# Two masked graph-attention layers: scores in key-major order with a lead of 20 chunk pairs, in place of query-major tiles with transposed probabilities

## The chip, the cores and the metric

The program runs on one core of a Trainium2 chip. The metric is device time in microseconds (us), from the start to the end of one execution; medians of several runs are compared. One further execution is profiled, and all rows shown come from it.

## The reference

There are N = 4096 nodes with D = 256 features and a boolean adjacency matrix adj. Layer 0 takes its queries from masked_x and its keys and values from x; layer 1 takes all three from layer 0's result x1.

```python
# layer 0
S = where(adj, (masked_x @ Wlq) @ (x @ Wlk).T / 16, -1e9)        # [4096, 4096]
g = (masked_x @ Wgq) @ (mean(x) @ Wgk).T / 16 ; e = masked_x @ Wes
m = max(rowmax(S), g, e)
den = sum(exp(S - m)) + exp(g - m) + exp(e - m)
res = (exp(S-m) @ (x@Wlv+blv) + exp(g-m)*(mean(x)@Wgv+bgv) + exp(e-m)*(masked_x@Wev+bev)) / den
x1  = layernorm(x + maximum(res, masked_x))
# layer 1
S = where(adj.T, (x1 @ Wq.T) @ (x1 @ Wk.T).T, -1e30)
out = layernorm(x1 + softmax(S) @ (x1 @ Wv.T))
```

All data are float32. TensorE gets its operands in float32r. To keep the precision, each operand is split into a high half (rounded by a copy on ScalarE) and a low half (the difference), and a product is made as high x high + high x low + low x high. "Half" below means one of these two.

## The kernel before, in words

The engines each have their own program, ordered by hand, and semaphores tie them together. A *tile* is 128 queries. The two layers' weight products are folded at the start: one weight matrix turns query rows into vectors that are multiplied with the rows of x themselves, so the keys are the transposed rows of x (`keys_hi`, `keys_lo`, both resident in SBUF for all 4096 rows). The values (`values`) are resident too, high and low half side by side, 512 columns for each of 32 chunks of 128 keys.

**Setup** (`units`, `key_value_unit`): slabs of x are loaded, transposed on PE (L511), split by ACT (`hi`, L703) and DVE (`lo`, L839), and multiplied with the value weights (L480). Layer 1 does the same with x1.

**Main loop** (`steps`): a step works on tile `cur` and on the next tile `nxt`. Scores come out as [query, key] (L575): the 128 queries are the stationary operand, the keys stream as 512 columns, four chunks of 1024 keys per tile. ACT turns the adjacency bytes into an additive mask (L731). DVE adds the mask and takes the row maximum in one instruction (L917). ACT takes the exponential with the negated row maximum as bias, and sums the row as it goes (L746). As the value product needs the keys on the partitions, PE then transposes the probabilities in blocks of 128x128 through PSUM (L587, 32 per tile, 2048 in all), ACT copies out the high half (L703) and DVE the low half (L839), in a ring of three groups of four blocks. The value product takes the high half against 512 columns, both halves of the values (L594), and the low half against the 256 columns of the high values (L596). PE's order interleaves the next tile's scores with the transposes and the value product. Query products (L480) and, in layer 0, edge values run inside the loop, once per two tiles.

After a tile DVE normalizes the sum, adds the global and edge terms, takes the maximum with masked_x, adds x and makes the statistics (L968 to L982); POOL takes the inverse deviation, normalizes and stores (L441 to L453). Layer 0 loads the adjacency row by row (L359), layer 1 by transposing DMAs (L364), all issued by SP.

The lines that the change and the steps of the prediction touch are these of `prob_transposes`, `values_product`, `scores`, `prob_hi`, `prob_lo`, `mask_scores`, `exp_chunk`, `key_value_unit` and the orders in the five `step` functions.

## Time and profile before

| | |
|---|---|
| runs | 3, median 1827.21 us (1826.24 to 1827.29) |
| profiled execution | span 1824.7 us, first to last instruction; its device time is not listed apart |
| instructions | 30401 |
| matmuls | 10448, each with its weight load |
| DMA | 72.6 MB, 40 GB/s over the span |
| granted TensorE clock | 0.999 of full speed (2.4 GHz) |

The page's busy times say how long each engine worked. Matmuls overlap in the array, so the mean duration of one is longer than its distance from the next; the distance is read from the chain of waits, where a run of n matmuls has one time. "Idle before" is the time an engine stood still ahead of a group, with what ended it.

### The profile page before, as it was taken

The numbers are of one execution on the slowest core, as the hardware profiler recorded it, in microseconds if no ns is written. First come the engines' busy times: TensorE is split into PE (matmuls) and PEld (weight loads), VectorE is DVE, ScalarE is ACT, GpSimd is POOL, SyncE is SP. The second block draws the span as 40 slices with busy tenths as digits, with TensorE's granted clock in tenths as the row PEclk, the third lists the DMA queues.
The fourth block names the chain that finished last, engine by engine and source line by source line (L and its number), as shares of the span: only waits on it lengthen the run. The fifth ranks groups of instructions, "written<-read, shape, count | busy, mean of one in ns | idle before, by whom it ended". The sixth has DMA issues, their size and how long they took to land.

```text
span 1824.7 us, 30401 instructions
## 1 busy us (share of the span) xinstructions
PE 1810.6 (99%) x10448; PEld 1577.3 (86%) x10448; DVE 975.1 (53%) x1984; ACT 931.9 (51%) x1496; POOL 178.6 (10%) x284
## 2 busy tenths in 40 slices
PE   8999999999999999999999999999999999999998
PEld 7888888888888888888898888888888888888887
DVE  5555555555555555555566444444444454444444
ACT  4545455445455455455366455445544554454453
POOL 1000100100100100101110110110111011001101
PEclk9999999999999999999999999999999999999999
DMA  5201011101011101011132111011111100111100
GB/s 176 76 27 47 29 37 46 46 26 46 29 37 46 46 26 45 29 37 46 39 99 54 35 29 34 15 31 29 34 34 34 29 23 23 29 34 34 34 6 12
DMA packets 105687, 72.63 MB, mean 40 GB/s; under 512 B 71451, under 2 KB 99004, under 8 KB 105660
## 3 DMA queue, kind: packets, MB, share of 16 engines
q1 hardware_dynamic: 102588, 63.89, 12.5%
q0 software_dynamic: 3072, 8.39, 1.2%
q8 instruction: 16, 0.26, 0.1%
q14 instruction: 11, 0.09, 0.0%
HBM read 46.04 MB, written 9.44 MB: 30 GB/s over the span
## 4 chain that ended last, share of the span: by engine, by line
PE 99%; DVE 0%; DMA 0%; ACT 0%; POOL 0%; issue 0%; SPq 0%; POOLq 0%; DVEq 0%
PE ps_scores L575 38%; PE ps_out L594 25%; PE ps_out L596 13%; PE ps_t L587 12%; PE ps_proj L480 4%; PE ps_scores L480 3%; PE ps_proj L594 1%; PE ps_t L511 1%; PE ps_scores L527 1%; PE ps_proj L596 0%; PE ps_proj L541 0%; PE ps_scores L496 0%; DMA raw_Wk<-in_L_gnn_Wk_dram 0%; SPq L329 0%; DVE x_lo L839 0%
## 5 line engine op out<-in xcount | busy, mean ns | idle before, releaser
L594 PE MATMUL ps_out<-values,pt_hi 128*128 128x512 f32 x1984 | 748.3, 413 | 0.0
L575 PE MATMUL ps_scores<-keys_hi,q_split 128*128 128x512 f32 x2048 | 575.7, 393 | 0.0
L596 PE MATMUL ps_out<-values,pt_lo 128*128 128x256 f32 x1984 | 558.3, 281 | 0.0
L731 ACT ACTIVATE mask<-adj 128x1024 bf16<-128x1024 uint8 x256 | 270.1, 1057 | 449.1 <-DVE row_max L917 449.0
L703 ACT ACTIVATE pt_hi<-ps_t 128x512 fp32r<-128x512 f32 x512 | 298.2, 595 | 354.1 <-PE ps_t L587 343.0
L917 DVE CUSTOM_DVE_ANT_0 probs<-ps_scores,mask 128x1024 f32<-128x1024 f32 x256 | 313.5, 1225 | 302.9 <-PE ps_scores L575 299.4
L839 DVE TENSOR_TENSOR pt_lo<-ps_t,pt_hi 128x512 fp32r<-128x512 f32 x512 | 347.4, 689 | 225.8 <-ACT pt_hi L703 220.5
L575 PEld LDWEIGHTS ps_scores<-keys_hi,q_split 128*128 128x128 f32 x2048 | 375.7, 188 | 74.0
L594 PEld LDWEIGHTS ps_out<-values,pt_hi 128*128 128x128 f32 x1984 | 373.5, 188 | 73.1
L596 PEld LDWEIGHTS ps_out<-values,pt_lo 128*128 128x128 f32 x1984 | 377.2, 190 | 0.0
L575 PE MATMUL ps_scores<-keys_lo,q_split 128*128 128x512 f32 x1024 | 315.9, 390 | 0.0
L587 PE MATMUL ps_t<-ident,probs 128*128 128x128 f32 x2048 | 296.5, 272 | 0.0
L746 ACT ACTIVATE probs<-probs,neg_max 128x1024 f32<-128x1024 f32 x256 | 291.9, 1143 | 0.0
L587 PEld LDWEIGHTS ps_t<-ident,probs 128*128 128x128 f32 x2048 | 242.8, 140 | 27.2
L575 PEld LDWEIGHTS ps_scores<-keys_lo,q_split 128*128 128x128 f32 x1024 | 192.2, 188 | 41.2
L441 POOL TENSOR_TENSOR var_eps<-mean_var,eps 128x1 f32<-128x1 f32 x64 | 11.9, 186 | 1529.4 <-DVE mean_var L982 1529.4
L446 POOL TENSOR_SCALAR out_rows<-rows_res,mean_var,rstd 128x256 f32<-128x256 f32 x64 | 78.9, 1232 | 17.0 <-issue 17.0
L968 DVE SCALAR_TENSOR_TENSOR y_tmp<-ps_out,rden,rows_max 128x256 f32<-128x256 f32 x31 | 15.0, 484 | 90.2 <-PE ps_out L596 90.2
L839 DVE TENSOR_TENSOR q_split<-ps_proj,q_split 128x512 fp32r<-128x512 f32 x32 | 22.1, 691 | 63.8 <-ACT q_split L703 63.8
L968 DVE SCALAR_TENSOR_TENSOR y_tmp<-ps_out,rden,y_tmp 128x256 f32<-128x256 f32 x31 | 15.0, 483 | 76.4 <-PE ps_out L596 76.4
L480 PE MATMUL ps_scores<-w_v,x_hi 128*128 128x256 f32 x256 | 52.2, 299 | 1.3 <-DVE x_lo L839 1.3
L746 ACT ACTIVATION_READ_ACCUMULATOR probs<-probs,neg_max 128x1 f32 x256 | 48.5, 190 | 0.0
(111 smaller groups left out, 943.3 us busy)
## 6 DMA issues: line engine op xcount, KB each, us to landing
adj<-in_adj_dram SPq DMA_DIRECT2D x32, 512.0 KB, 4.2
rows_q<-in_L_gnn_masked_x_dram SPq DMA_DIRECT2D x16, 256.0 KB, 2.7
slab<-in_x_dram SPq DMA_DIRECT2D x8, 512.0 KB, 3.4
rows_max<-in_L_gnn_masked_x_dram SPq DMA_DIRECT2D x32, 128.0 KB, 2.1
rows_res<-in_x_dram SPq DMA_DIRECT2D x32, 128.0 KB, 2.1
x_rows<-out_rows POOLq DMA_DIRECT2D x32, 128.0 KB, 2.5
slab<-x_rows SPq DMA_DIRECT2D x8, 512.0 KB, 4.0
rows_max<-x_rows SPq DMA_DIRECT2D x32, 128.0 KB, 2.1
```

What stands on the lines that cost most here:

```text
L446: nc.gpsimd.tensor_scalar(out_rows[:, t.par], rows_res[:, t.par], mean_var[:, t.par, 0:1], rstd[:], ALU.subtract, ALU.mult).then_inc(norme ...
L480: last = nc.tensor.matmul(dst, lhs(i, h), rhs(j, h), start=start and n == 0, stop=stop and n == len(terms) - 1)
L575: last = nc.tensor.matmul(dst[:, b * BANK:(b + 1) * BANK], q_split[:, k, h, t.par * P:(t.par + 1) * P], keys[:, h, col:col + BANK], start= ...
L587: last = nc.tensor.transpose(ps_t[g % 2][:, b * P:(b + 1) * P], probs[:, t.par, col:col + P], ident[:])
L594: nc.tensor.matmul(dst[:], pt_hi[:, g % RING, sl], values[:, j, :], start=j == 0, stop=False, skip_group_check=True)
L596: last = nc.tensor.matmul(dst[:, 0:D], pt_lo[:, g % RING, sl], values[:, j, 0:D], start=False, stop=j == TILES - 1, skip_group_check=True)
L703: return nc.scalar.activation(dst, src, ACT.Copy, **kw)
L731: nc.scalar.activation(mask[:, c], src, ACT.Copy, scale=-MASKED[t.layer], bias=MASKED[t.layer]).then_inc(mask_set, 1)
L746: nc.scalar.activation(chunk, chunk, ACT.Exp, bias=neg_max[:, t.par:t.par + 1], accum_out=sums[:, t.par, c:c + 1]).then_inc(exped, 1)
L839: return nc.vector.tensor_tensor(dst, src, f32(hi_half), ALU.subtract)
L917: nc.vector.tensor_tensor_reduce(out=probs[:, t.par, c * CHUNK:(c + 1) * CHUNK], in0=ps_scores[c % 2][:], in1=mask[:, c], scale=1.0, scala ...
L968: epi_then(t, k, nc.vector.scalar_tensor_tensor(out=y_tmp[:], in0=product[:, 0:D], scalar=r, in1=add, op0=ALU.mult, op1=ALU.add))
```

## The change

The kernel is written anew around another layout, and all its loops are unrolled.

- Scores stand as [key, query]. The stationary operand is a chunk of 128 keys, the moving one 512 queries, a *block*; there are 8 blocks per layer. Two chunks make a *pair*, a step handles one pair, 16 steps make a block, 128 a layer. The probabilities then have the keys on the partitions, and no transposes of them are made.
- The step's products are `values_product(t)` and then `scores(t + 20)`. The scores of the pairs between lie in 20 slots of SBUF (10 MB in all), masked by DVE (two additions of 512 columns). The low halves of the probabilities take the slots' place.
- DVE keeps a running maximum over the pairs of a block, per key lane. At the block's end PE transposes it (4 blocks), DVE reduces it to one number per query and spreads it, and PE transposes it back (4 more), so that PSUM bank `ps_m` holds each query's maximum on all partitions; `shift_scores` subtracts it. ACT's exponential has no bias and sums nothing.
- The sum of a row comes out of the value product: the values have two columns of ones beside them (258 columns). Three matmuls of 258, 256 and 258 columns take the place of one of 512 and one of 256.
- The low half of the probabilities is made by POOL (one subtraction of 128x1024), the high half by ACT.
- Values aren't resident. They are stored to DRAM in setup from two staging buffers (`vstage`), 1 MB per group of 512 keys, and come back in a ring of three pairs (0.53 MB each) that SP loads two steps ahead.
- All query and edge vectors of layer 0 are made in setup and stored to DRAM, as are the queries of layer 1; one block's queries are loaded in the loop. Layer 0 now loads the adjacency with transposing DMAs, layer 1 without.
- The transposes and splits of the first six groups of layer 1's keys stand in the last steps of layer 0. The epilogue works on 512 rows and is spread over steps 0 to 9 (layer 0) or 0 to 4 (layer 1) of the following block; ACT normalizes, SP stores.

The diff, cut to its core:

```diff
--- before.py
+++ after.py
-CHUNK = 1024
-CHUNKS = N // CHUNK
...
+QB = 512
+LEAD = 20
+SLOTS = 20
+EXP_LEAD = 2
+RING = 3
+SBANKS = 3
+W = D + 2
+ROW = 2 * D + 2
...
+        slots = place("slots", [P, SLOTS, 2 * QB], F32)
+        vring = place("vring", [P, RING, 2 * ROW], F32R)
+        probs_hi = place("probs_hi", [P, RING, 2 * QB], F32R)
+        vstage = [place(f"vstage{k}", [P, 4, ROW], F32R, [stage_at + 16 * ROW * k]) for k in range(2)]
...
-            def prob_transposes(t, g):
-                if g % 2 == 0:
-                    pe.wait_ge(exped, t.n * CHUNKS + (g // 2 + 1))
-                for b in range(GROUP):
-                    col = (g * GROUP + b) * P
-                    last = nc.tensor.transpose(ps_t[g % 2][:, b * P:(b + 1) * P], probs[:, t.par, col:col + P],
-                                               ident[:])
-                last.then_inc(pt_mm, 1)
...
+            def load_v(layer, t):
...
+                wait_past(sp, pv_mm, p.g - RING + 1)
+                sp.dma_start(f32(vring[:, p.g % RING]), v_kept[layer][p.i]).then_inc(in_v[p.g % RING], 16)
...
+            def probs_low(p):
+                pool.wait_ge(p_hi, p.g + 1)
+                nc.gpsimd.tensor_tensor(probs_lo[:, p.slot], pair_slot(p), f32(probs_hi[:, p.g % RING]), ALU.subtract
+                                        ).then_inc(p_lo, 1)
...
+            def scores(p):
+                if p.i == 0:
+                    pe.wait_ge(q_lo, p.m + 1)
+                for par in range(2):
+                    n = 2 * p.g + par
+                    c = 2 * p.i + par
+                    wait_past(pe, masked, n - SBANKS + 1)
+                    dst = ps_s[:, n % SBANKS * BANK:(n % SBANKS + 1) * BANK]
+                    last = split_mm(dst, lambda k, h: (keys_hi, keys_lo)[k][:, h, c * P:(c + 1) * P],
+                                    lambda k, h: q_split[:, p.block % 2, k, h])
+                    last.then_inc(s_mm, 1)
...
+            def max_transposes(layer, b):
+                m = BLOCKS * layer + b
+                pe.wait_ge(run_set, m + 1)
+                wait_past(pe, shifted, PAIRS * m)
+                for j in range(QT):
+                    last = nc.tensor.transpose(ps_m[:, j * P:(j + 1) * P], run_one[:, j * P:(j + 1) * P], ident[:])
+                last.then_inc(t1_mm, 1)
+
+            def max_broadcast(layer, b):
+                pe.wait_ge(max_set, BLOCKS * layer + b + 1)
+                for j in range(QT):
+                    last = nc.tensor.transpose(ps_m[:, j * P:(j + 1) * P], max_rows[:, j], ident[:])
+                last.then_inc(t2_mm, 1)
...
+            def values_product(p):
+                pe.wait_ge(in_v[p.g % RING], 16 * (p.g // RING + 1))
+                pe.wait_ge(p_lo, p.g + 1)
...
+                    for j in range(QT):
+                        if first and j % 2 == 0:
+                            wait_past(pe, acc_out, 2 * p.m - 1 + j // 2)
+                        part = slice(par * QB + j * P, par * QB + (j + 1) * P)
+                        hi, lo = probs_hi[:, ring, part], probs_lo[:, p.slot, part]
+                        nc.tensor.matmul(acc[:, j, 0:W], hi, v[:, 0:W], start=first, stop=False, skip_group_check=True)
+                        nc.tensor.matmul(acc[:, j, 0:D], hi, v[:, W:ROW], start=False, stop=False, skip_group_check=True)
+                        last = nc.tensor.matmul(acc[:, j, 0:W], lo, v[:, 0:W], start=False, stop=final,
+                                                skip_group_check=True)
+                last.then_inc(pv_mm, 1)
...
+            def step(layer, t):
+                b = block_at(layer, t, -2)
+                if b is not None:
+                    max_broadcast(layer, b)
+                if Pair(layer, t).real:
+                    values_product(Pair(layer, t))
+                b = block_at(layer, t, -3)
+                if b is not None:
+                    max_transposes(layer, b)
+                if Pair(layer, t + LEAD).real:
+                    scores(Pair(layer, t + LEAD))
+                if layer == 0 and t >= NEXT_KEYS and (t - NEXT_KEYS) % 2 == 0 and (t - NEXT_KEYS) // 2 < EARLY:
+                    key_transposes(1, (t - NEXT_KEYS) // 2)
...
+            for b in range(2, BLOCKS):
+                query_transposes(b)
+                query_products(0, b)
+                edge_products(b - 1)
+            edge_products(BLOCKS - 1)
+            pe.wait_ge(qp_out, BLOCKS)
+            for t in range(-LEAD, STEPS):
+                step(0, t)
+            key_transposes(1, EARLY)
+            for g in range(BLOCKS - 1):
+                value_products(1, g)
+            for b in range(4):
+                query_products(1, b)
+            pe.wait_ge(qp_out, BLOCKS + 4)
+            key_transposes(1, BLOCKS - 1)
+            value_products(1, BLOCKS - 1)
+            for b in range(4, BLOCKS):
+                query_products(1, b)
+            pe.wait_ge(qp_out, 2 * BLOCKS)
+            for t in range(-LEAD, STEPS):
+                step(1, t)
...
+            def values_high(layer, g):
+                act.wait_ge(val_mm, BLOCKS * layer + g + 1)
+                act.wait_ge(stage_ones, 2 * layer + 2)
+                if g >= 2:
+                    act.wait_ge(out_v[g % 2], 16 * (BLOCKS // 2 * layer + g // 2))
+                copy(vstage[g % 2][:, :, 0:D], half_banks(ps_acc, g % 2).rearrange("p (t d) -> p t d", t=4)
+                     ).then_inc(val_hi, 1)
...
+            def exp_pair(p):
+                act.wait_ge(shifted, p.g + 1)
+                nc.scalar.activation(pair_slot(p), pair_slot(p), ACT.Exp).then_inc(exped, 1)
+
+            def probs_high(p):
+                act.wait_ge(exped, p.g + 1)
+                wait_past(act, pv_mm, p.g - RING + 1)
+                copy(probs_hi[:, p.g % RING], pair_slot(p)).then_inc(p_hi, 1)
+            def acc_rows(layer, b):
+                m = BLOCKS * layer + b
+                act.wait_ge(pv_mm, PAIRS * (m + 1))
+                wait_past(act, out_rows, 16 * m)
+                for k in range(2):
+                    copy(accs[:, 2 * k:2 * k + 2], acc[:, 2 * k:2 * k + 2, 0:W]).then_inc(acc_out, 1)
...
+            def mask_scores(p):
...
+                for par in range(2):
+                    n = 2 * p.g + par
+                    dve.wait_ge(s_mm, n + 1)
+                    nc.vector.tensor_tensor(slots[:, p.slot, par * QB:(par + 1) * QB],
+                                            ps_s[:, n % SBANKS * BANK:(n % SBANKS + 1) * BANK], mask[:, p.g % 2, par], ALU.add
+                                            ).then_inc(masked, 1)
...
+            def running_max(p):
...
+                nc.vector.tensor_tensor(run[:], before, pair_slot(p), ALU.max).then_inc(run_step, 1)
+                if p.i == PAIRS - 1:
+                    dve.wait_ge(run_step, done)
+                    nc.vector.tensor_tensor(run_one[:], run[:, 0:QB], run[:, QB:2 * QB], ALU.max).then_inc(run_set, 1)
...
+            def set_max(layer, b):
+                m = BLOCKS * layer + b
+                dve.wait_ge(t1_mm, m + 1)
+                nc.vector.tensor_reduce(row_max[:], ps_m.rearrange("p (j k) -> p j k", j=QT), AX.X, ALU.max
+                                        ).then_inc(max_step, 1)
...
+                spread = row_max[:].rearrange("p (j o) -> p j o", o=1).to_broadcast([P, QT, P])
+                nc.vector.tensor_copy(max_rows[:], spread).then_inc(max_set, 1)
...
+            def shift_scores(p):
+                if p.i == 0:
+                    dve.wait_ge(t2_mm, p.m + 1)
+                by = ps_m.rearrange("p (o q) -> p o q", o=1).to_broadcast([P, 2, QB])
+                s = pair_slot(p).rearrange("p (two q) -> p two q", two=2)
+                nc.vector.tensor_tensor(s, s, by, ALU.subtract).then_inc(shifted, 1)
...
+            def step(layer, t):
+                s, p = Pair(layer, t + LEAD - 1), Pair(layer, t + EXP_LEAD)
+                if s.real:
+                    mask_scores(s)
+                if p.real:
+                    shift_scores(p)
+                if s.real:
+                    running_max(s)
+                b = block_at(layer, t, -3)
+                if b is not None:
+                    set_max(layer, b)
+                b = block_at(layer, t, -LEAD - 2)
+                if b:
+                    query_low(layer, b)
+                for e in range(LAST):
+                    b = block_at(layer, t, PAIRS + e)
+                    if b is not None:
+                        epilogue(layer, e, b)
+                if layer == 0 and t > NEXT_KEYS and (t - NEXT_KEYS) % 2 == 1 and t // 2 - NEXT_KEYS // 2 < EARLY:
+                    keys_low(1, (t - NEXT_KEYS) // 2)
+
...
```

## Rows read from the trace of the kernel before

**Rows 1.** The page: busy us, share of the span and instructions of each engine.
```profile
PE 1810.6 (99%) x10448; PEld 1577.3 (86%) x10448; DVE 975.1 (53%) x1984; ACT 931.9 (51%) x1496; POOL 178.6 (10%) x284
```
**Rows 2.** The page, chain of waits by line: shares of the span.
```profile
PE ps_scores L575 38%; PE ps_out L594 25%; PE ps_out L596 13%; PE ps_t L587 12%; PE ps_proj L480 4%; PE ps_scores L480 3%; PE ps_proj L594 1%; PE ps_t L511 1%; PE ps_scores L527 1%; PE ps_proj L596 0%; PE ps_proj L541 0%; PE ps_scores L496 0%; DMA raw_Wk<-in_L_gnn_Wk_dram 0%; SPq L329 0%; DVE x_lo L839 0%
...
by line: PE ps_scores L575 38.3%; PE ps_out L594 25.5%; PE ps_out L596 13.0%; PE ps_t L587 12.3%; PE ps_proj L480 3.8%; PE ps_scores L480 2.6%; PE ps_proj L594 0.8%; PE ps_t L511 0.8%; PE ps_scores L527 0.5%; PE ps_proj L596 0.4%; PE ps_pro
```
**Rows 3.** Waits of PE: for what, us in total, times, longest.
```profile
PE ps_t L488 <- DMA raw_Wlk<-in_L_gnn_Wlk_dram: 4.5, 1, 4.5
PE ps_scores L480 <- DVE x_lo L839: 1.3, 2, 1.1
```
**Rows 4.** Pieces of the chain, 905 to 985 us: start, us, what.
```profile
904.88 2.72 PE ps_scores L575 x12
...
911.23 0.44 PE ps_t L587 x4
...
947.80 1.43 PE ps_scores L480 x12
```
**Rows 5.** The chain in setup (start, us, what), and stretches: busy us, clock, DMA.
```profile
62.24 2.96 PE ps_scores L575 x12
...
940.52 0.49 DVE y_tmp L968
...
972.95 19.07 PE ps_scores L575 x84
...
0.00:20.00 20.00, 14.51 (x74) 12.22 (x74) 7.92 (x13) 7.87 (x14) 2.12 (x13) 1.00 0.76 241
...
1800.00:1825.00 25.00, 17.39 (x110) 15.28 (x108) 8.76 (x19) 6.93 (x12) 5.20 (x8) 0.92 0.03 11
```
**Rows 6.** Groups of DVE: shapes, count, busy us, mean ns, idle before.
```profile
L839 DVE TENSOR_TENSOR pt_lo<-ps_t,pt_hi 128x512 fp32r<-128x512 f32 x512 | 347.4, 689 | 225.8 <-ACT pt_hi L703 220.5 <-DVE y_tmp L949 3.4
L917 DVE CUSTOM_DVE_ANT_0 probs<-ps_scores,mask 128x1024 f32<-128x1024 f32 x256 | 313.5, 1225 | 302.9 <-PE ps_scores L575 299.4 <-issue 3.3
...
L980 DVE BATCH_NORM_STATS2 stats<-rows_res 128x6 f32<-128x256 f32 x64 | 27.3, 427 | 2.2
```
**Rows 7.** Groups of ACT, same columns.
```profile
L746 ACT ACTIVATE probs<-probs,neg_max 128x1024 f32<-128x1024 f32 x256 | 291.9, 1143 | 0.0
L731 ACT ACTIVATE mask<-adj 128x1024 bf16<-128x1024 uint8 x256 | 270.1, 1057 | 449.1 <-DVE row_max L917 449.0
...
L703 ACT ACTIVATE keys_hi<-x_hi 128x512 f32 x16 | 10.1, 633 | 0.0
```
**Rows 8.** Groups of POOL, same columns.
```profile
L446 POOL TENSOR_SCALAR out_rows<-rows_res,mean_var,rstd 128x256 f32<-128x256 f32 x64 | 78.9, 1232 | 17.0 <-issue 17.0
...
L463 POOL CAST keys_lo<-x_lo 128x512 fp32r<-128x512 f32 x8 | 4.9, 616 | 29.1 <-DVE x_lo L839 29.1
```
**Rows 9.** DMA issues: KB each, median us to landing.
```profile
adj<-in_adj_dram SPq DMA_DIRECT2D x32, 512.0 KB, 4.2
...
slab<-in_x_dram SPq DMA_DIRECT2D x8, 512.0 KB, 3.4
...
adj<-in_adj_dram SPq DMA_TRANSPOSE x64, 3.6
w_kept<-w_v SPq DMA_DIRECT2D x1, 512.0 KB, 4.9
w_kept<-w_q SPq DMA_DIRECT2D x1, 512.0 KB, 5.5
```
**Rows 10.** Timeline of the end: start, us, instruction [idle before <-releaser].
```profile
1817.53 0.48 DVE L968 SCALAR_TENSOR_TENSOR y_tmp<-ps_proj,rden,rows_max 128x256 f32<-128x256 f32 x1 [2.95 <-PE ps_proj L596]
...
1822.02 0.64 POOL L453 DMA_DIRECT2D out_dram<-out_rows  x1 [0.29 <-POOL out_rows L446]
```

1590 lines of the change are left out of this document (831 added, 759 removed).

## The prediction

> **What bounds the kernel now.** I read the page's engine totals first [rows 1]: PE is busy 1810.6 of 1824.7 us, while DVE, ACT and POOL are busy 975, 932 and 179 us. A busy PE can be a waiting one, so the chain of waits comes next [rows 2]: scores (L575) 38.3% of the span, the value product (L594 and L596, both destinations) 39.7%, the transposes of the probabilities (L587) 12.3%, all other shares PE too. The waits of PE [rows 3] are some 6 us, all at the start. So time is gained only by removing PE instructions, and everything removed comes off one for one until another engine is late. 12.3% of 1824.7 is 224 us for 2048 transposes, 0.109 us each.
>
> The sum needs the pitch of an instruction in a run, not the duration of one (413 ns for L594 is its latency). The pieces of the chain give it [rows 4]: 12 matmuls of 512 columns take 2.72 us (0.227 each), 12 of 256 columns, each with its own weight load, 1.43 (0.119), 4 transposes 0.44 (0.11).
>
> **The change, main loop.** A step handles a pair of key chunks (256 keys) for 512 queries; there are 128 per layer, 256 in all. PE in a step:
> - Scores: 2 chunks x 6 matmuls of 512 columns, as many as before: 2.72 us.
> - Value product: 2 chunks x 4 query tiles x 3 matmuls of 258, 256 and 258 columns = 24. The 512-column one is now two. Two runs of 12 of 256 columns are 2.86; two extra columns in 16 of them at 0.227/512 us a column add 0.01: 2.87. In no row is there a 258-column run; the next rows on either side are 0.119 and 0.227, and I take the near one. Of before the same work was 39.7% of the span, 724 us; now 256 x 2.87 = 735, so +11.
> - The 2048 transposes go (-224). 8 per block of 512 queries come: 128 x 0.11 = 14.
>
> Main work: 256 x (2.72 + 2.87) + 14 = 1445 us. A full step is 5.59 us, and the other engines must fit in it.
>
> DVE: two masks of 512 columns from PSUM at 0.69 (L839's shape), subtraction and running maximum at 1.22 each (1024 columns, L917) [rows 6] = 3.8, about 4.0 with gaps. The epilogue is spread over steps 0 to 9 of a block; its dearest are four STTs of 0.48 (L968 [rows 10]) or four bn_stats of 0.43. Such a step is 5.9 us, three in a row, so DVE falls behind by about 1 us. The subtraction for step t+2 ends some 2 us into step t; exponential, copy and POOL's low half follow; the product wants them at 11.2 us. That leaves over 4 us. ACT: mask 1.06, exponential at most 1.14, copy 1.06 (two of the 0.63 us at most) [rows 7]: 3.3 us. Its extra wait, acc_rows, stands behind the exponential and waits for the block's last product; it copies during PE's 2.72 us of scores, so PE gets its banks in time and only the copy for step t+2 is late, within the 4 us.
>
> POOL gets one subtraction of 1024 columns with two SBUF inputs. No row shows it. From one side: a one-input CAST of 512 columns is 0.62 us, so 1.2 for 1024. From the other: L446's two operations on 256 columns take 1.23, so 4.9 for 1024 [rows 8]. I take 2.5, two CASTs' worth of reading, nearer to the CAST since both do little arithmetic. At 2.5 it is free in a full step. At 4.9 it is still under 5.59, but in the last 20 steps of each layer PE has no scores left and a step is 2.87 us: 2 x 20 x (4.9 - 2.87) = 81 us. A gain is excluded; the work is new. The Trainium skill (GPSIMD Engine Reference, Performance versus the Vector engine) gives 4.5 us for a two-input add of 2048 columns; an estimate by that page is 2.3 us, and the sum stays as it is.
>
> Stream of values: 0.53 MB per step through SP, issued two steps (11 us) ahead. Loads of 0.5 MB land in 3.4 to 4.2 us, a transposing load of the adjacency (now layer 0's; layer 1 loads it straight) in 3.6 [rows 9]; both together fit. In the last 20 steps of layer 0, three megabytes for layer 1 are queued before a value load with under 9 us to go: I put a wait of 5 us there (0 to 15).
>
> At a block's end PE transposes the maximum behind a product, DVE reduces and spreads it (0.7 + 0.2 + 0.7 and gaps) during the scores, PE transposes it back at the next step. Hidden, except in the first block of a layer, where there are no products yet: 3 us each. There the 20 filling steps hold 2.72 us of PE against 2.7 of DVE (two masks, a maximum, gaps): a tie, plus query_low and set_max. I add 2.5 each: with the above 11 us for both layers.
>
> **The change, setup of layer 0.** Before, scores start at 62 us [rows 5], with most queries and edge values still to come inside the loop. Now all come first. Keys and values: PE 8 x (0.88 + 2.87) = 30 after some 13 us of weights as before. But vstage has two buffers of 1 MB: copy 1.1, low half 1.2, store, then the next but one. A store of 0.5 MB lands in 4.9 to 5.5 us [rows 9]; I take 7.5 for 1 MB (4.9 to 11). So 10 us per two groups, 5 per group where PE needs 3.75: the last low half ends near 58 us. Then 8 query blocks, in PE's order: transposes 0.88, wait for high and low halves (1.06 + 1.22 + gaps = 2.5), query product 2.72, edge values of the block before 2.87, 9 us each, 72; two small global products and the last halves, 5. Scores start at 135 us.
>
> **Setup of layer 1.** Six key groups' transposes go under layer 0's end, on PE at 0.88: 5. Then values at 5 us per group by the stores (30 + 4), queries 0 to 3 and the last key group behind them (14), last values 3, queries 4 to 7 11: 62. Before, this stage ran from 940 to 973 us [rows 5].
>
> **Tail.** Before 6 us from the last product to the last issue [rows 10]. Now four tiles: copies 1.3, weights 0.5, STTs 2, statistics 2.6, POOL 1, normalizing 1.7, the 0.5 MB store 5: 14.
>
> **Sum.** 1445 + 135 + 5 + 62 + 11 + 5 + 14 = 1677 us of span. Of the profiled execution only its span, 1824.7, is given; the runs' median 1827.2 lies 2.5 above it. 1677 + 2.5 = **1680 us**, a gain of 147: 224 less transposes, minus 11 and 14 on PE, and the rest goes into waits of setup.
>
> **Rivals.**
> - POOL is slow. At 4.9 us it paces both drains: 1680 + 81 = 1761. For it: L446. Against it: the CAST. Chance 0.12.
> - The clock falls in setup. PE idles 2.5 of every 9 us for 72 us. If it went to the lower of its two levels, 1.2 GHz, the 6.5 us of PE work per block would double: +52, 1732. For it: 0.92 of full clock in the last 25 us, where PE has stopped. Against it: 1.00 in the first 20 us, with PE busy 14.5 [rows 5]. Chance 0.08.
> - Slower: DVE and POOL exclude each other. Today POOL works 10% of the time, so the trace says nothing of the two side by side. If each POOL subtraction blocked DVE for all its 2.5 us, a step would be 4.0 + 2.5 = 6.5, +0.91 over 216 full steps = 197, and drains 1.25 + 2.5 = 3.75, +0.88 x 40 = 35: 1680 + 232 = 1912. It decides from a step of 6.27 (147 us over 216 full steps, + 0.68), a POOL price of about 2.3. Against it: the order of a step. The running maximum, the DVE instruction with two SBUF inputs, follows the subtraction at once and ends 1.2 us later, while POOL starts only after the exponential and the copy, 2.2 us later. Chance 0.07. The Trainium skill (SBUF — State Buffer, Who interferes with whom) has such a lock, held for a whole instruction, against DVE instructions with two SBUF inputs. Masks and the shift have one, so by the page the phases above dodge it except in epilogue steps; no row here shows it.
> - The setup hides better or the stores land in 5 us: 1650. Inside the likeliest case.
>
> **Numbers.** Forecast 0.68, its own range 1650 to 1715 (stores 4.9 to 11 us per megabyte are -13 to +25, queue wait -5 to +10, fills +-5). POOL 0.12, clock 0.08, lock 0.07, and 0.05 for something else that costs 50 us or more in a program with no loops left, a quarter of it above 1827. The range for 8 in 10 is 1645 to 1755. Faster by over 0.2% (less can't be told from no change here): 0.91; slower 0.08; same 0.01.
>
> **What would show it.** Right: L587's group gone; a full step of 5.6 us with PE busy throughout; PE's waits in setup on ACT and DVE halves (query blocks, 2.5 us each) and, behind them, ACT waiting on stores; scores starting near 135 us; a gap of some 60 us of setup between layers. POOL's subtraction near 2.5. Wrong: PE waiting for the low half in full steps (lock or DVE), steps of 4.9 in the drains (POOL), a granted clock under 0.9 in setup, or PE waiting for value loads.

## The result and the profile after

The changed kernel takes 1756.8 us (median of 4 runs, 1753.3 to 1757.7) against 1827.1 before: a ratio of 0.961 [0.960, 0.963], 70 us gained. Forecast were 1680 us and a gain of 147, with a range of 1645 to 1755. The forecast's span was 1677 us, the profiled span is 1754.6; the 78 us between them are what this section and the next take apart.

The page of the changed kernel: engine totals, granted clock in 40 slices, chain of waits by engine and by line, and groups of instructions (out<-in, shapes, count | busy us, mean ns | idle before, releaser).

```profile
PE 1640.1 (93%) x10372; PEld 1486.8 (85%) x10372; DVE 1208.3 (69%) x1510; ACT 912.3 (52%) x953; POOL 664.8 (38%) x309
...
PEclk9889999999999999999998899999999999999998
...
PE 73%; DVE 12%; issue 7%; ACT 4%; DMA 2%; POOL 1%; SPq 0%; POOLq 0%; ACTq 0%; DVEq 0%
PE ps_s L523 37%; PE ps_acc L695 10%; PE ps_acc L697 10%; PE ps_acc L696 10%; DVE slots L1021 4%; PE ps_acc L523 3%; DVE slots L975 3%; DVE run L992 2%; POOL probs_lo L484 1%; ACT slots L823 1%; DMA xslab<-in_x_dram 1%; DMA q_kept<-qstage 1
...
L484 POOL TENSOR_TENSOR probs_lo<-slots,probs_hi 128x1024 fp32r<-128x1024 f32 x256 | 627.2, 2452 | 1020.9 <-ACT probs_hi L772 1020.8
```

PE is busy 1640 us of a span of 1755 where it was busy 1811 of 1825 [rows 1]. So PE's busy time fell by 171 us, and the span by 70: a hundred microseconds have become waits. Before, nearly all of the chain was PE [rows 2]; now 73% is, with 12% DVE and 4% ACT. The transposes (L587) are gone from it. POOL's subtraction, which no row of before showed, takes 2.452 us.

The waits of PE (for what, us in total, times, longest), which were 6 us [rows 3]:

```profile
PE ps_acc L695 <- POOL probs_lo L484: 20.6, 10, 7.0
PE ps_s L523 <- DVE r_split L927: 15.8, 7, 2.4
PE ps_s L670 <- DVE slots L1021: 15.7, 12, 1.3
PE ps_s L555 <- DMA xslab<-in_x_dram: 10.3, 3, 5.4
PE ps_s L555 <- ACT qstage L772: 9.2, 1, 9.2
PE ps_s L676 <- DVE max_rows L1009: 7.1, 2, 3.6
```

Read from the first and last scores and value products of each layer in the trace, the run falls into these stretches (a fill is the 20 steps with scores alone, a full step has both, a drain has value products alone):

| stretch | predicted us | measured us | difference |
|---|---|---|---|
| setup of layer 0, to the first scores | 135 | 143.0 | +8.0 |
| two fills | 2 x 59.9 | 2 x 57.6 | -4.6 |
| two times 108 full steps | 2 x 610.7 | 2 x 623.5 | +25.6 |
| drain of layer 0 (key groups and queue wait included) | 67.4 | 91.9 | +24.5 |
| drain of layer 1 | 57.4 | 74.3 | +16.9 |
| setup of layer 1 | 62 | 70.7 | +8.7 |
| tail | 14 | 12.4 | -1.6 |

The sum of the last column is 77.5 us, the whole difference. Over half of it (41 us) is in the two drains, a third in the full steps.

**The drains.** DVE's groups in the changed kernel, same columns as above:

```profile
L992 DVE TENSOR_TENSOR run<-run,slots 128x1024 f32<-128x1024 f32 x224 | 289.9, 1294 | 1.0
L995 DVE TENSOR_TENSOR run_one<-run 128x512 f32<-128x512 f32 x16 | 37.3, 2331 | 0.5
L927 DVE TENSOR_TENSOR q_split<-ebuf,q_split 128x1024 fp32r<-128x1024 f32 x16 | 36.1, 2257 | 24.4 <-ACT q_split L772 24.4
L1071 DVE SCALAR_TENSOR_TENSOR accs<-accs,rden,rows_max 128x256 f32<-128x256 f32 x32 | 19.3, 664 | 0.0
...
L1009 DVE COPY max_rows<-row_max 128x512 f32<-128x512 f32 x16 | 11.1, 693 | 0.6
L1105 DVE SCALAR_TENSOR_TENSOR shift<-mean_var,rstd 128x4 f32<-128x4 f32 x16 | 6.8, 428 | 10.5 <-POOL rstd L493 10.5
```

L995 is a maximum of 512 columns. An instruction of this shape, with one input in PSUM, took 0.69 us in the trace of before [rows 6]; here L995 takes 2.33 in the mean. L927 on SBUF queries takes 2.26 in the mean where the same instruction on PSUM is 1.22; the products L1071 take 0.66 against 0.48 [rows 10]; L1105 works on four columns and takes 0.43. All of these have both tensor inputs in SBUF; the copy L1009 has one, and comes into it in experiment 2. The timeline shows beside what (start, us, instruction). In groups between dots: two steps before a block's end, the block's end, a step in the drain of layer 0, and one in the drain of layer 1; DVE's rows stand above POOL's:

```profile
447.55 2.60 DVE L927 TENSOR_TENSOR q_split<-ebuf,q_split 128x1024 fp32r<-128x1024 f32 x1 [2.03 <-ACT q_split L772]
...
446.65 2.43 POOL L484 TENSOR_TENSOR probs_lo<-slots,probs_hi 128x1024 fp32r<-128x1024 f32 x1 [3.19 <-ACT probs_hi L772]
...
455.87 2.41 DVE L992 TENSOR_TENSOR run<-run,slots 128x1024 f32<-128x1024 f32 x1
458.31 2.87 DVE L995 TENSOR_TENSOR run_one<-run 128x512 f32<-128x512 f32 x1
...
454.75 2.45 POOL L484 TENSOR_TENSOR probs_lo<-slots,probs_hi 128x1024 fp32r<-128x1024 f32 x1 [5.67 <-ACT probs_hi L772]
458.21 2.42 POOL L484 TENSOR_TENSOR probs_lo<-slots,probs_hi 128x1024 fp32r<-128x1024 f32 x1 [1.01 <-ACT probs_hi L772]
...
850.27 6.00 DVE L1052 SCALAR_TENSOR_TENSOR ebuf<-ebuf,dot_w,blv_bc 128x256 f32<-128x256 f32 x4
...
850.68 4.92 POOL L484 TENSOR_TENSOR probs_lo<-slots,probs_hi 128x1024 fp32r<-128x1024 f32 x2 [3.07 <-ACT probs_hi L772]
...
1688.51 7.62 DVE L1071 SCALAR_TENSOR_TENSOR accs<-accs,rden,rows_max 128x256 f32<-128x256 f32 x4
...
1687.94 7.51 POOL L484 TENSOR_TENSOR probs_lo<-slots,probs_hi 128x1024 fp32r<-128x1024 f32 x3 [2.91 <-ACT probs_hi L772]
```

Two steps before the block's end the low half of the next block's queries (L927) lies beside a POOL subtraction, takes 2.60 us and makes DVE late. At the end POOL is at work from 454.75 to 457.20; the running maximum starts at 455.87 and ends at 458.28, 1.1 us after POOL is done, which is about its own time. The next subtraction starts at 458.21, 0.1 us ahead of L995, and L995 ends at 461.18, 0.55 us after POOL. In the drains four products of 0.48 us last 6.0 us beside two POOL subtractions, and 7.6 us beside three. In layer 1 the next shift of the scores starts behind them at 1696.05, the exponential waits 5.35 us for it, and PE then waits for the low half. This looks like the rival "DVE and POOL exclude each other", in the places where the order of a step doesn't dodge it; experiment 2 tests it.

**The clock.** PE lost more than the waits. The granted clock was below full in both drains (stretch, us, then busy us of PE, PEld, DVE, ACT, POOL, clock, DMA share, GB/s):

```profile
824.10:916.00 91.90, 69.57 (x538) 67.34 (x537) 53.47 (x58) 46.12 (x49) 45.67 (x21) 0.94 0.58 191
1667.80:1742.20 74.40, 64.08 (x490) 63.09 (x488) 38.27 (x39) 39.77 (x42) 45.80 (x21) 0.93 0.45 145
```

Some 40 products in each drain, behind PE's waits, stand about 0.21 us apart and not 0.12, which is 3.7 us in each. In the setup of layer 1 the clock was 0.57 from 966 to 976 us, and 24 matmuls of one kind (a group's value products) took 2.98 us early in that setup and 5.49 there (start, us, what):

```profile
917.48 2.98 PE ps_acc L523 x24
...
968.57 5.49 PE ps_acc L523 x24
```

### The profile page after: what moved, and what is told of

Same layout as the page of the kernel before. It is cut to its first block, busy times and chain, and to the rows that moved or that the text cites. A ratio compares the mean times of both kernels' runs of the same rounds, so it can differ in the third digit from the quotient of the medians.

```text
span 1754.6 us, 25584 instructions
## 1 busy us (share of the span) xinstructions
PE 1640.1 (93%) x10372; PEld 1486.8 (85%) x10372; DVE 1208.3 (69%) x1510; ACT 912.3 (52%) x953; POOL 664.8 (38%) x309
## 4 chain that ended last, share of the span: by engine, by line
PE 73%; DVE 12%; issue 7%; ACT 4%; DMA 2%; POOL 1%; SPq 0%; POOLq 0%; ACTq 0%; DVEq 0%
PE ps_s L523 37%; PE ps_acc L695 10%; PE ps_acc L697 10%; PE ps_acc L696 10%; DVE slots L1021 4%; PE ps_acc L523 3%; DVE slots L975 3%; DVE run L992 2%; POOL probs_lo L484 1%; ACT slots L823 1%; DMA xslab<-in_x_dram 1%; DMA q_kept<-qstage 1%; ACT q_split L772 1%; DVE accs L1071 1%; PE ps_s L670 1%
## 5 line engine op out<-in xcount | busy, mean ns | idle before, releaser
L484 POOL TENSOR_TENSOR probs_lo<-slots,probs_hi 128x1024 fp32r<-128x1024 f32 x256 | 627.2, 2452 | 1020.9 <-ACT probs_hi L772 1020.8
L523 PE MATMUL ps_s<-q_split,keys_hi 128*128 128x512 f32 x2048 | 636.7, 392 | 3.9 <-DVE q_split L927 2.8
L695 PE MATMUL ps_acc<-vring,probs_hi 128*128 128x258 f32 x2048 | 588.2, 287 | 23.5 <-POOL probs_lo L484 20.6
L697 PE MATMUL ps_acc<-vring,probs_lo 128*128 128x258 f32 x2048 | 582.3, 284 | 0.0
L696 PE MATMUL ps_acc<-vring,probs_hi 128*128 128x256 f32 x2048 | 580.7, 284 | 0.0
L975 DVE TENSOR_TENSOR slots<-ps_s,mask 128x512 f32<-128x512 f32 x512 | 348.6, 688 | 292.7 <-PE ps_s L523 290.4
L523 PEld LDWEIGHTS ps_s<-q_split,keys_hi 128*128 128x128 f32 x2048 | 369.5, 188 | 71.7 <-issue 3.0
L695 PEld LDWEIGHTS ps_acc<-vring,probs_hi 128*128 128x128 f32 x2048 | 389.5, 190 | 34.4 <-issue 26.4
L523 PE MATMUL ps_s<-q_split,keys_lo 128*128 128x512 f32 x1024 | 403.1, 394 | 0.0
L696 PEld LDWEIGHTS ps_acc<-vring,probs_hi 128*128 128x128 f32 x2048 | 393.4, 192 | 9.4
L697 PEld LDWEIGHTS ps_acc<-vring,probs_lo 128*128 128x128 f32 x2048 | 391.6, 191 | 0.0
L927 DVE TENSOR_TENSOR keys_lo<-ps_s,keys_hi 128x1024 fp32r<-128x1024 f32 x16 | 19.6, 1222 | 63.0 <-ACT keys_hi L772 63.0
L927 DVE TENSOR_TENSOR q_split<-ebuf,q_split 128x1024 fp32r<-128x1024 f32 x16 | 36.1, 2257 | 24.4 <-ACT q_split L772 24.4
```

The lines of the kernel that those rows point to most:

```text
L484: nc.gpsimd.tensor_tensor(probs_lo[:, p.slot], pair_slot(p), f32(probs_hi[:, p.g % RING]), ALU.subtract).then_inc(p_lo, 1)
L523: last = nc.tensor.matmul(dst, lhs(i, h), rhs(j, h), start=n == 0, stop=n == len(terms) - 1)
L695: nc.tensor.matmul(acc[:, j, 0:W], hi, v[:, 0:W], start=first, stop=False, skip_group_check=True)
L696: nc.tensor.matmul(acc[:, j, 0:D], hi, v[:, W:ROW], start=False, stop=False, skip_group_check=True)
L697: last = nc.tensor.matmul(acc[:, j, 0:W], lo, v[:, 0:W], start=False, stop=final, skip_group_check=True)
L927: return nc.vector.tensor_tensor(dst, src, f32(hi_half), ALU.subtract)
```

## The experiments

Ratios are to the kernel before, with 95% intervals. The gain of an experiment is told against the changed kernel's 1756.8 us.

**1. Are the transposes worth what the chain says?** In the kernel before, each group of four transposes does only the first (three of four blocks of the probabilities are left out, 1536 transposes in all).

```diff
-                for b in range(GROUP):
+                for b in range(1):
```

> The kernel before, with only the first of every four transposes of the probabilities; 1536 of 2048 are left out, and three quarters of the transposed bank keep old contents. ACT and DVE still copy all of it. Theory (PE bound; each transpose comes off at 0.11 us): 1827 - 1536 x 0.109 = about 1660 us. Rival (the copies of ACT and DVE between the transposes and the product become the bound as soon as PE gets shorter, so that the 224 us were never to be had in full): 1700 us or more, with PE waiting for the low half.

Measured: 1655.6 us, ratio 0.906 [0.905, 0.908]. 171 us for 1536 transposes is 0.111 us each, by [rows 4] it was 0.11. PE was the bound, and what is taken from it comes off one for one, up to 171 us at least. So the 147 us that were forecast were there to be had; what is missing was lost in what the change added.

**2. Is it the lock?** POOL's subtraction becomes two fills of the same buffer (the low halves are left out). POOL stays busy for a similar time at the same place, and reads nothing.

```diff
-                nc.gpsimd.tensor_tensor(probs_lo[:, p.slot], pair_slot(p), f32(probs_hi[:, p.g % RING]), ALU.subtract
-                                        ).then_inc(p_lo, 1)
+                nc.gpsimd.memset(f32(probs_lo[:, p.slot]), 0.0).then_inc(p_fill, 1)
+                pool.wait_ge(p_fill, p.g + 1)
+                nc.gpsimd.memset(f32(probs_lo[:, p.slot]), 0.0).then_inc(p_lo, 1)
```

> Leaves out the low halves of the probabilities: POOL fills the 1024 columns with zero twice, one fill after the other, and reads nothing; all other instructions stay. Theory (a DVE instruction with two SBUF inputs stands still while POOL's subtraction reads SBUF): in full steps and drains every STT is 0.48 us, the 512-column maximum about 0.7 instead of 2.3, the 1024-column one 1.22 and not 1.29 in the mean; the step at a block's end falls from 7.9 to about 6.1 us, the drains from 92 and 74 to under 75 and about 60 us; 1690 to 1705 us. Rival (the length of the chain subtract, exponential, copy, POOL's 2.4 us sets drains and block ends): the drains shrink only by what the fills are shorter than 2.4 us, and the DVE instructions keep their lengths of 2 us and more; 1740 to 1755 us if the fills last 2.4 us.

Measured: 1721.8 us, 0.943 [0.942, 0.945], 35 us gained. A fill took 0.96 us, so POOL's part was 1.9 us and not 2.45, and the time gained is not the lock's alone; the durations of single DVE instructions tell the two apart. Drains 83.1 and 62.7 us (from 91.9 and 74.3), full steps 614.6 and 617.7 (from 623.5), the step at a block's end 6.4 and 7.0 (from 7.9). DVE's groups in this run:

```profile
L994 DVE TENSOR_TENSOR run<-run,slots 128x1024 f32<-128x1024 f32 x224 | 273.0, 1219 | 1.0
L997 DVE TENSOR_TENSOR run_one<-run 128x512 f32<-128x512 f32 x16 | 11.1, 692 | 0.5
L929 DVE TENSOR_TENSOR q_split<-ebuf,q_split 128x1024 fp32r<-128x1024 f32 x16 | 19.6, 1223 | 24.4 <-ACT q_split L774 24.4
L1073 DVE SCALAR_TENSOR_TENSOR accs<-accs,rden,rows_max 128x256 f32<-128x256 f32 x32 | 13.3, 478 | 0.0
...
L1011 DVE COPY max_rows<-row_max 128x512 f32<-128x512 f32 x16 | 16.8, 1051 | 0.5
L1008 DVE TENSOR_SCALAR row_max<-row_max 128x4 f32<-128x4 f32 x8 | 6.3, 786 | 0.3
L1107 DVE SCALAR_TENSOR_TENSOR shift<-mean_var,rstd 128x4 f32<-128x4 f32 x16 | 2.5, 156 | 10.9 <-POOL rstd L495 10.9
```

Every instruction with two SBUF inputs in these rows has a short time, whatever stands beside it: 0.69, 1.22, 0.48, 0.16. What blocks them is a POOL instruction that reads, not a busy POOL. Two got dearer in the mean, the spread of the maximum (L1009, here L1011: 0.69 to 1.05) and the floor of the row maximum (L1006, here L1008: 0.17 to 0.79); these have one SBUF input and write SBUF. The spread takes 0.43 us alone, and 1.05 at 462.78 us of this run, beside a POOL fill that starts at 462.60. The Trainium skill (SBUF — State Buffer, Who interferes with whom) has both: two SBUF inputs contend with POOL instructions that read SBUF and not with those that only write it, while copies and tensor-scalar forms can, where their operands allow it, enter a mode that contends either way. This case's rows agree with both halves.

**3. The low halves of the drain on DVE.** For the last 18 steps of each layer DVE does the subtraction, POOL none.

```diff
...
+                low_of = Pair(layer, t + 1)
+                if low_of.real and low_of.t >= BY_DVE:
+                    dve.wait_ge(p_hi, low_of.g + 1)
+                    nc.vector.tensor_tensor(probs_lo[:, low_of.slot], pair_slot(low_of), f32(probs_hi[:, low_of.g % RING]),
+                                            ALU.subtract).then_inc(p_lo_dve, 1)
```

> In the last steps of a layer (pairs 110 to 127, where PE has no scores left) DVE makes the low half instead of POOL, one step later in its order; 36 of 256 subtractions move. Nothing is left out. Theory (POOL and DVE exclude each other): DVE has 1.22 + 1.22 us of work per step of 2.87 plus 12 us of epilogue and six key halves, and nothing stands still; the drains fall from 92 and 74 to about 72 and 62 us, in all about 1725 us, the full steps unchanged. Rival (DVE is simply too busy in the drains): DVE gets 18 x 1.22 = 22 us more work per drain, and the time grows, to 1775 or more.

Measured: 1739.5 us, 0.952 [0.951, 0.954], 17.3 gained. Drains 84.9 and 62.8; full steps unchanged at 623.5. Layer 1's drain comes to the same 62.8 us as with the fills, by quite another way of removing the lock. So a POOL part of 1.9 us that reads nothing and a DVE part of 1.2 us give the same drain: it isn't the length of the low half that counts there. The granted clock in that stretch is back at 1.00, and of the 11.6 us gained some 3 are the products that are no longer slow. In layer 0 seven microseconds went, and its drain is still 22 us longer than layer 1's.

**4. The key groups of the drain, two steps later on DVE.** As 3, and the low halves of layer 1's keys are put at the steps after their high halves.

```diff
...
+                k = t - NEXT_KEYS - 2
+                if layer == 0 and k >= 0 and k % 2 == 0 and k // 2 < EARLY:
+                    keys_low(1, k // 2)
...
-                if layer == 0 and t > NEXT_KEYS and (t - NEXT_KEYS) % 2 == 1 and t // 2 - NEXT_KEYS // 2 < EARLY:
-                    keys_low(1, (t - NEXT_KEYS) // 2)
```

> As the kernel in which DVE makes the low halves of pairs 110 to 127, and besides the low halves of the next layer's keys stand one step later in DVE's order, behind the shift of the scores. Nothing is left out. That kernel took 1739.5 us and its drain of layer 0 still 85 us, in steps of 5.4 us where a key group falls. Theory (in those steps DVE waits for ACT's key copy, which stands behind the exponential, which waits for DVE's next shift: a loop through both engines' orders): the drain of layer 0 falls to about 72 us, in all about 1726 us. Rival (DVE's sum of work, 65 us and gaps, sets it): the drain stays over 80 us and the time at 1736 or more.

Measured: 1735.2 us, 0.950 [0.948, 0.951]; drain of layer 0 79.8 (from 84.9), at the edge of what the rival said. The order on DVE was worth 5 us there and not all of the rest.

**5. The row work of that drain cut short.** As 4, with the rows of block 6 of layer 0 worked on 8 of 256 columns.

```diff
...
+            def cut(layer, b):
+                return 8 if layer == 0 and b == BLOCKS - 2 else D
...
-                    ins = nc.vector.scalar_tensor_tensor(out=accs[:, j, 0:D], in0=accs[:, j, 0:D], scalar=rden[:, j:j + 1],
-                                                         in1=tile_of(plus, j), op0=ALU.mult, op1=ALU.add)
+                    n = cut(layer, b)
+                    ins = nc.vector.scalar_tensor_tensor(out=accs[:, j, 0:n], in0=accs[:, j, 0:n], scalar=rden[:, j:j + 1],
+                                                         in1=tile_of(plus, j, n), op0=ALU.mult, op1=ALU.add)
...
```

> As the kernel in which DVE computes the low halves of the last 18 steps and the key groups' low halves come two steps later (1735 us, drains 79.8 and 62.8 us), but the row work of layer 0's next to last block, which falls into its drain, is done on 8 of 256 columns (this leaves out the rest of these rows). It takes some 10 us of DVE's work out of the drain: 12 products of 0.48, a maximum and a sum over 1024 columns at about 1.2, four statistics of 0.43. Theory: the drain of layer 0 is held by the sum of DVE's work, so it shortens by 8 to 10 us, from 80 to 71, and the kernel to 1726. Rival: it is held by PE's turns with DVE and ACT over the six key groups (transposes, copy, low half, one after the other in one pair of banks), and the row work lies in gaps of that chain: drain 78 to 80, kernel 1734.

Measured: 1728.2 us, 0.947 [0.945, 0.949]. The two drains of layer 0, experiment 4 and then 5 (columns as above):

```profile
827.80:907.60 79.80, 69.44 (x538) 66.00 (x537) 61.39 (x76) 46.22 (x49) 2.54 (x3) 0.98 0.67 220
```

```profile
823.50:899.60 76.10, 69.09 (x538) 66.88 (x537) 55.45 (x76) 45.91 (x49) 2.47 (x3) 0.96 0.70 231
```

DVE has 5.9 us less to do and the drain is 3.7 us shorter. Against layer 1's 62.8 us, 13 remain, of which 5 are PE's own six groups of key transposes. Both theories were wrong as stated: DVE isn't full (55 of 76 us) and the row work isn't in free gaps either. Of the rest, some 8 us, 3 are the clock: it was 0.57 from 881 to 889 us, behind a wait of PE of 2.8 us, and 36 products of this drain stood 0.21 us apart. How the other 5 divide between the turns over the one pair of banks and the load of x that one group waits for (1.1 us) is open.

**6. The maximum behind the scores.** At the end of every block but a layer's first, the transposes of the maximum go behind the next scores, and the transposes back behind the next value product.

```diff
...
+                if back:
+                    max_broadcast(layer, back)
...
                 if Pair(layer, t + LEAD).real:
                     scores(Pair(layer, t + LEAD))
+                if out_of:
+                    max_transposes(layer, out_of)
```

> For all blocks but the first of a layer PE transposes the block's maximum after the scores of the step and not ahead of them, and transposes it back after the next value product and not ahead of it. Nothing is left out. Theory (the 2.3 us that the step at a block's end is too long are PE's wait for a late DVE, whose shift of the block before is not done when the product ends): PE's waits move into the 2.8 us of scores, the step at a block's end falls from 7.94 to 6.1 us at most, two steps together from 13.6 to about 12.2, 14 times: about 1730 us. Rival (DVE is late for good there, and whatever stands behind it waits as long): the wait turns up one step later at the low half or at the masks, 1755 us.

Measured: 1745.3 us, 0.955 [0.954, 0.957], 11.5 gained. The steps at a block's end are 6.0 and 6.7 us (from 7.9 and 5.7), 108 full steps 617.4 (from 623.5), near what the fills gave. The full steps account for 12 us. The drain of layer 1 is 4.6 us shorter (69.7), and in layer 0 setup, fill and drain together are 5 us longer, of which 1.4 are a fill in which the clock was 0.92 in its first 20 us; such a fill turns up in other profiled runs too, whatever the edit.

**7. Do the streamed values cost anything?** From the fourth pair on, each load of the ring brings 64 of 1028 columns (the rest of the values is left out).

```diff
-                sp.dma_start(f32(vring[:, p.g % RING]), v_kept[layer][p.i]).then_inc(in_v[p.g % RING], 16)
+                n = 2 * ROW if p.g < RING else 64
+                sp.dma_start(f32(vring[:, p.g % RING, 0:n]), v_kept[layer][p.i][:, 0:n]).then_inc(in_v[p.g % RING], 16)
```

> Leaves out most of the stream of values: from the fourth pair on a load brings 64 of 1028 columns, the number of loads and all waits stay. Theory (the stream is hidden: a load lands in 3.4 us and has 11, and no wait of PE is put down to it): 1752 to 1757 us, the full step 5.65 us as before, at most some us less in the drain of layer 0, where three megabytes for layer 1 stand in the same queue. Rival (the streaming of 94 GB/s is what makes a full step 5.65 instead of the 5.59 us of the sum, or delays the adjacency and query loads): a step of 5.60 and 1735 us or less.

Measured: 1759.5 us, 0.963 [0.961, 0.964]; steps of 5.65 us and drains of 93.5 and 74.3 (91.9 and 74.3). 125 MB less to move, and nothing gained: the stream is hidden.

**8. Query rows transposed one block ahead.** In layer 0's setup the transposes and halves of block b+1 stand ahead of block b's products on PE, ACT and DVE, and a block's edge products follow its query products at once.

```diff
...
-            for b in range(2, BLOCKS):
-                query_transposes(b)
+            for b in range(1, BLOCKS):
+                if b + 1 < BLOCKS:
+                    query_transposes(b + 1)
                 query_products(0, b)
-                edge_products(b - 1)
-            edge_products(BLOCKS - 1)
+                edge_products(b)
...
```

> In the setup of layer 0, PE transposes the masked rows of block b+1 ahead of the query product of block b, and the edge product of block b follows its query product at once. So the halves of b+1 are made while PE multiplies. Nothing is left out. Theory (PE's 2.5 us waits per block and, through them, the lower clock at which the query products ran at 4.5 instead of 2.7 us, cost this stage about 4 us per block): scores start at about 113 us instead of 143, in all about 1725 us. Rival (the stage is bound by its stores and loads, 1.5 MB per block at 10.7 us): scores start within 5 us of 143. Second rival (the clock stays down for a reason other than the waits): the waits go but the products stay at 4.5 us, scores start near 125.

Measured: 1732.3 us, 0.949 [0.947, 0.951], 24.5 gained; scores start at 118.3 us instead of 143.0. Pieces of the chain of the changed kernel (the transposes of block 1, then block 2 whole), then a block of this run (start, us, what):

```profile
62.15 0.89 PE ps_s L585 x8
...
72.87 0.89 PE ps_s L585 x8
73.78 1.03 ACT r_split L772
74.84 1.24 DVE r_split L927
76.12 4.60 PE ps_s L523 x12
80.72 2.87 PE ps_acc L523 x24
```

```profile
83.87 0.88 PE ps_s L585 x8
84.75 2.76 PE ps_s L523 x12
87.51 2.86 PE ps_acc L523 x24
```

The wait for the two halves (1.03 and 1.24 us) is gone, and with it something more: the same 12 matmuls take 2.76 us and not 4.60 (one block of the seven excepted, which took 3.02 there). The granted clock says why; of the changed kernel, by stretches (columns as before):

```profile
0.00:20.00 20.00, 13.85 (x91) 13.00 (x92) 8.10 (x10) 9.69 (x12) 9.24 (x15) 1.00 0.92 296
20.00:40.00 20.00, 14.87 (x122) 14.06 (x121) 10.56 (x10) 7.82 (x8) 7.70 (x4) 0.98 0.99 354
...
60.00:80.00 20.00, 16.04 (x85) 13.80 (x84) 5.06 (x10) 4.30 (x5) 0.00 (x0) 0.84 0.60 184
80.00:100.00 20.00, 15.26 (x85) 13.22 (x84) 5.38 (x8) 4.10 (x4) 0.00 (x0) 0.84 0.46 158
```

It is 0.84 from 60 to 100 us, between its levels of 1.2 and 2.4 GHz; in experiment 8 it was 0.94 from 60 to 80 us and then 1.00.

**9. Layer 1's setup: short query stores.** Layer 1 stores 64 of 1024 columns of its query products and reads layer 0's queries (its own are left out).

```diff
-                sp.dma_start(q_kept[layer][b], qstage[b % 2][:].rearrange("p h q -> p (h q)")).then_inc(out_q[b % 2], 16)
+                n = H * QB if layer == 0 else 64
+                sp.dma_start(q_kept[layer][b][:, 0:n], qstage[b % 2][:].rearrange("p h q -> p (h q)")[:, 0:n]
+                             ).then_inc(out_q[b % 2], 16)
...
-                sp.dma_start(ebuf[:], q_kept[layer][b]).then_inc(in_q, 16)
+                sp.dma_start(ebuf[:], q_kept[0][b]).then_inc(in_q, 16)
```

> The changed kernel, but layer 1's stores of query products write 64 of 1024 columns, and layer 1 reads layer 0's kept queries in their place (this leaves out layer 1's queries). Theory: the setup of layer 1 took 70.7 us instead of 62 because ACT waited 9.2 us for a query stage whose store stood behind the value stores and the x rows' store and load, so scores of layer 1 start 7 to 9 us earlier (62 to 64 us after the last value product), 1748 us. Rival: the stage is paced by the value stores of 1 MB and by the residual path before group 7 (store of the rows, then the load), and the query stores wait behind those anyway: under 3 us gained, 1754 or more.

Measured: 1754.3 us, 0.961 [0.959, 0.963]; 67.4 us from the last value product to the first scores instead of 70.7. My theory was wrong and the rival nearly right: a store of a sixteenth of the bytes still took 6.25 us to land beside the 1 MB store of values, against 7.48, so its bytes were not what it mostly waited for.

**10. The query load last.** SP issues the load of the first queries, which waits for their store, behind the stores of products 1 to 3.

```diff
-            store_q(1, 0)
+            for b in range(4):
+                store_q(1, b)
             load_q(1, 0)
-            for b in range(1, 4):
-                store_q(1, b)
```

> The changed kernel with one transfer later in SP's order: in the setup of layer 1 the load of the first queries, which waits until their store has landed, is issued behind the stores of query products 1 to 3 and not behind the first. Theory: ACT's 9.2 us wait for a free query stage is the time in which SP stands at that load, with the store of products 1 queued behind it; one landing (7.5 us) goes from the chain, partly replaced by four 0.5 MB stores side by side: scores of layer 1 start 4 to 7 us earlier (64 to 67 us after the last value product instead of 70.7), 1751 us. Rival: the landings are slow because the DMA engines are full (the first 7.5 us with a 1 MB store of values beside it), so what is issued earlier lands later: under 2 us, 1755.

Measured: 1755.1 us, 0.960 [0.959, 0.962]. The total can't be told from the changed kernel's; the stretch in question is 66.9 us instead of 70.7. The chain there (start, us, what), changed kernel first:

```profile
949.92 7.48 DMA q_kept<-qstage
957.41 0.34 SPq L325
957.80 5.26 DMA q_kept<-qstage
```

```profile
956.43 7.95 DMA q_kept<-qstage
```

The step on SP (L325) and the second landing behind it are gone: one landing of 7.95 in place of 7.48 and 5.26. It confirms SP's order as one cause of this stage's lateness, worth 4 us. In the profiled run the fill and the drain of layer 0 were 1.5 us longer each, which the edit doesn't touch, and that took most of it back; the fill had a clock of 0.92 in its first 20 us, where the changed kernel's had 1.00.

**11 and 12. All together.** First experiments 4, 6 and 8 in one kernel, then with 10 as well, and with the last block's maximum transposed back at the old place, ahead of the value product (its drain has no scores to hide in).

```diff
...
+                late = back is not None and 0 < back < BLOCKS - 1
+                if back is not None and not late:
+                    max_broadcast(layer, back)
...
```

> The three changes that each took time off, in one kernel: rows of queries transposed one block ahead in setup, the block's maximum transposed behind the scores, and the low halves of the last 18 steps of each layer computed by DVE with the key groups' low halves two steps later. Theory: the three stalls lie in different stretches and are separate, so the gains add: 24.5 + 11.5 + 21.5 = 57.5 us off the changed kernel's 1757, 1699 us (1695 to 1704). Scores start near 118 us, full steps 617 us, drains near 80 and 60. Rival: the boundary change and the drain change share DVE's time at the last block's start, or the earlier start of layer 0 is paid back by the setup of layer 1, which waits for its own stores: 1708 or more.

> Everything that took time off in one kernel: query rows one block ahead in layer 0's setup, low halves of the last 18 steps by DVE with the key groups two steps later, the block's maximum transposed behind scores and back behind the value product (the last block of a layer keeps the old order of the second, since it has no scores to hide in and the first shift waits for it), and the query load of layer 1's setup behind the stores. The kernel with the first three took 1700.8 us with drains of 83.6 and 64.1, where 79.8 and 62.8 had been measured without the boundary change. Theory: 3 to 5 us of these come back by the old order of the last block, and 4 to 7 by the query load: 1690 to 1694. Rival: the last block's lateness comes from its first transposes or from DVE, and the load brings under 2: 1697 to 1700.

Measured: 1700.8 us, 0.931 [0.929, 0.933], and 1691.7 us, 0.926 [0.925, 0.927]. The first gained 56 where the parts sum to 57.6; its drains were 83.6 and 64.1. The second has drains of 81.0 and 62.9 and 66.9 us between the layers. The page of the last:

```profile
PE 1626.9 (96%) x10372; PEld 1474.4 (87%) x10372; DVE 1260.5 (75%) x1546; ACT 912.0 (54%) x953; POOL 578.3 (34%) x273
```

This kernel is 135 us faster than the one before the change, and 65 faster than the change as it was made.

## Why the prediction was wrong

**The transposes, right.** 224 us for 2048 by the chain; experiment 1 gives 0.111 each. PE's busy time fell by 171 us, where 224 less 11 and 14, so 199, was forecast: the products stand a little further apart than taken (13 us, below), and the clock slowed others.

**DVE and POOL in the drains and at block ends: the step that failed.** The prediction had the lock as a rival, with a chance of 0.07, priced it for every full step (+0.91 us each) and for the drains (+0.88), and put it at nothing in its sum because a step's order dodges it "except in epilogue steps". In a full step that is what happened: 5.65 us, and the running maximum takes 1.29 us in the mean with POOL against 1.22 with fills. The exception was named and priced at nothing, and it named too few: the low half of the next block's queries (L927) and the 512-column maximum (L995) have two SBUF inputs too and stand in no epilogue step. It fell where there is no slack. In the drains a step has 2.87 us of PE, POOL alone needs 2.45, and the row work of a whole block (products of two SBUF inputs) lies there: DVE's next shift comes late, and the exponential, the copy and POOL's part, which follow it, come late at PE. Taking the lock away in two ways brought layer 1's drain from 74.3 to 62.7 and 62.8 us. In the first DVE, with the same work, was busy 28.7 us of that stretch instead of 38.3. In the second of them DVE does more work than before the edit (48.9 against 38.3 us in that stretch), and the drain is still shorter. Of the 11.6 us, 8 are two places where the row work lay (steps of 5.7 and 4.3, then 5.5 and 4.5 us, are 2.9 again) and 3 are at the last block's start, where the copy L1009 took 2.57 us beside a subtraction. The 5 us left over 57.4 are mostly there, which the prediction called hidden; there are no scores left there to hide it.

The drain of layer 0 had 24.5 us too much, although the 5 us put down for a value load did not come: no product there waited for a value load. Moving the low halves to DVE took 7.0, putting the key groups later 5.1, cutting the row work 3.7 more; the last may be work that the layer needs. Of the 13 us that then remain over layer 1's drain, 5 are the key groups' transposes, which the sum had, 3 the clock, and about 5 stay without a proven cause.

**Block ends in full steps: called hidden, +2.3 us each.** At their prices alone the two maxima in the timeline would have ended near 457.8 us and not at 461.2. PE's transposes wait for the shift that stands behind them on DVE (15.7 us over 12 such ends, L670), and the wait can't be hidden because the transposes stand ahead of the scores. Either removing the lock (6.4 to 7.0 us a step) or moving the transposes behind the scores (experiment 6) recovers 6 to 9 us a layer. An end took 7.93 us where 5.65 and 0.88 of transposes were owed: 1.4 x 12 = 17 us of the full steps' +25.6. The rest is size alone: the step is 5.65 us where 5.59 was forecast, 0.06 x 216 = 13 us, more than half of it in the scores (2.76 us for 12 matmuls where [rows 4] had 2.72). The two make 30; of the 4 too many, 3.5 are the transposes of two ends per layer that were counted here and fell into the fill and the drain.

**POOL's price, right.** 2.5 forecast, 2.452 measured. The estimate by the Trainium skill (GPSIMD Engine Reference, Performance versus the Vector engine) was 2.3, 6% low. The rival of a POOL at 4.9 us is out.

**The clock: the rival came true in setup at a fifth of its price, and outside setup too.** The prediction gave 0.08 to a fall of the clock in the query stage and +52 us, by doubling all of PE's 6.5 us per block. The clock did fall (0.84), but only the 12 matmuls that follow the wait slowed, from 2.76 to between 4.45 and 4.63 us in six of seven blocks; the transposes stayed at 0.89 and the edge products at 2.88. Seven blocks took 73.4 us (62.15 to 135.57) instead of 63: +10. The last halves took 7.4 instead of 5: +2. The stages ahead gave 5 back (block 1 starts at 62.15, by the sum at 58 + 9): a store of 1 MB landed in 4.4 us where 7.5 was taken. These make the +8, so the error is as small as it is partly by luck. In the drains, which the rival didn't name, the slower products are 3.7 us each.

**Setup of layer 1, +8.7.** Forecast as PE's work behind stores at a steady rate. What came is a chain at the end of it: the store of the last rows of layer 0, their load, then query stores that share the engines with a 1 MB store, with SP standing at a load in between. SP's order was 4 us of it. The clock was more: in the chain of that stage 8 transposes of a key group took 1.98 us where the group before had taken 0.87, and two runs of 24 matmuls took 4.61 and 5.49 where the first had taken 2.98, some 5 us in all.

**Stream of values, fills, tail, right** within 5 us; no value load was waited for in a full step.

The forecast was 77 us off because three terms taken at nothing had one sign: the lock with the waits it causes in the drains (most of 41 us) and at block ends (17), and the clock, some 10 us in the query stage, 5 in the setup of layer 1 and 7 inside the drains' 41.
